# Decoder layer on one core: row order of the stacked operands, a second set of cross-part buffers, and the place of the projection matmuls in a step

## The diff under test

Four things change. The stacked rows stand in another order: row by row with the three copies or parts beside each other, so that the outer dimension of a load's source is the 24 rows and not the 3 parts. This holds for the self loads, which were so far one transfer with an outer dimension of 3, and for the cross loads, which were six transfers of 24 rows per batch and become two of 72 rows. The three cross parts get two sets of buffers, used by turns, and the wait for the stores looks two jobs back. In a self step PE does the job's share at place "b" after `pv` and `turn`, no longer ahead of them.

```diff
     full, square = sb("full", [128, 2, GT]), sb("square", [128, 2, GT])
     rest = {"self": sb("rest_self", [128, 2, GT]), "cross": sb("rest_cross", [128, GT])}
     part = {"self": [sb(f"self_part{p}", [128, 2, GT], bf16) for p in range(PARTS)],
-            "cross": [sb(f"cross_part{p}", [128, 1, GT], bf16) for p in range(PARTS)]}
+            "cross": [[sb(f"cross_part{p}{s}", [128, 1, GT], bf16) for s in range(2)] for p in range(PARTS)]}
     nhigh, nmid, nrest, npart = sb("nhigh", [128, GT], bf16), sb("nmid", [128, GT], bf16), sb("nrest", [128, GT]), sb("npart", [128, GT], bf16)
 
     stat_done, aggr_done, log_done, rstd_done, xn_done = (sem(n) for n in ("stats", "aggr", "log", "rstd", "xn"))
...
                 eng.wait_ge(stored[K][g - 1], all_stored[K])
         else:
             n = cross_jobs.index((K, g))
-            if n:
-                other, before = cross_jobs[n - 1]
+            if n >= 2:
+                other, before = cross_jobs[n - 2]
                 eng.wait_ge(stored[other][before], all_stored[other])
+
+    def part_of(K, g, p):
+
+        return part["self"][p] if K == "self" else part["cross"][p][cross_jobs.index((K, g)) % 2]
 
     def context(sp, g):
 
...
                 dve.wait_ge(low_done[other], before + 1)
             dve.wait_ge(high_done[K], g + 1)
             dve.scalar_tensor_tensor(out=rest["cross"][:, :], in0=ps[:, SPARE_BANK, :], scalar=t["bk" if K == "ctx" else "bq"],
-                                     in1=part["cross"][0][:, 0, :], op0=ALU.add, op1=ALU.subtract).then_inc(rest_done[K], 1)
+                                     in1=part_of(K, g, 0)[:, 0, :], op0=ALU.add, op1=ALU.subtract).then_inc(rest_done[K], 1)
 
         def add_v(g):
             dve.wait_ge(v_ready["ctx"], g + 1)
...
         q, k = rows[b, 0, 0:QROWS, :, :], rows[b, 1, 0:QROWS, :, :]
         line = H * S
 
-        sp.dma_start(qrows[s][0:PROD, :, :], bass.AP(rows.tensor, q.offset, [[0, PARTS], [line, QROWS], [1, line]])).then_inc(rows_in[s], 16)
+        sp.dma_start(qrows[s][0:PROD, :, :], bass.AP(rows.tensor, q.offset, [[line, QROWS], [0, PARTS], [1, line]])).then_inc(rows_in[s], 16)
         for copy in range(2):
             sp.dma_start(krows[s][0:PROD, copy, :, :],
-                         bass.AP(rows.tensor, k.offset, [[HD * line, PARTS], [line, QROWS], [1, line]])).then_inc(rows_in[s], 16)
+                         bass.AP(rows.tensor, k.offset, [[line, QROWS], [HD * line, PARTS], [1, line]])).then_inc(rows_in[s], 16)
         sp.dma_start(qrows[s][PROD:KR, :, :], rows[b, 0, QROWS:QROWS + NRM, :, :]).then_inc(rows_in[s], 16)
         sp.dma_start(krows[s][PROD:KR, 1, :, :], rows[b, 1, (2 * PARTS - 1) * HD:(2 * PARTS - 1) * HD + NRM, :, :]).then_inc(rows_in[s], 16)
 
...
             taken("a")
             scores(u)
             turn_on(u - 5)
-            taken("b")
             pv(u - 4)
             turn(u - 3)
+            taken("b")
         return step
 
     def scalar(act):
...
         if b % GB == 0:
             sp.wait_ge(*t["stored"]["ctx"][b // GB])
             sp.wait_ge(*t["stored"]["xq"][b // GB])
-        for r in range(PARTS):
-            q0 = r * QROWS
-            sp.dma_start(qrows[s][q0:q0 + QROWS, :, :], t["rows_cross"][b, 0, 0:QROWS, :, :]).then_inc(rows_in[s], 16)
-            sp.dma_start(krows[s][q0:q0 + QROWS, 0, :, :], t["rows_cross"][b, 1, r * HD:r * HD + QROWS, :, :]).then_inc(rows_in[s], 16)
+        rows, line = t["rows_cross"], H * S
+        q, k = rows[b, 0, 0:QROWS, :, :], rows[b, 1, 0:QROWS, :, :]
+        sp.dma_start(qrows[s][0:PROD, :, :], bass.AP(rows.tensor, q.offset, [[line, QROWS], [0, PARTS], [1, line]])).then_inc(rows_in[s], 16)
+        sp.dma_start(krows[s][0:PROD, 0, :, :], bass.AP(rows.tensor, k.offset, [[line, QROWS], [HD * line, PARTS], [1, line]])).then_inc(rows_in[s], 16)
 
     def sync(sp):
         def step(c, taken):
```

More of the change, by code:

```diff
@@ L297, in project @@
     ways = {"self": 2, "ctx": 1, "xq": 1}
-    home = {"self": "self", "ctx": "cross", "xq": "cross"}
     cross_jobs = [(K, g) for K, g in JOBS if K != "self"]
@@ L385, in store @@
         def store(K, g):
-            rows, sides, parts = rows_of[K], sides_of[K], part[home[K]]
+            rows, sides = rows_of[K], sides_of[K]
             for p, done in enumerate((high_done, middle_done, low_done)):
@@ L389, in store @@
                     sp.wait_ge(done[K], ways[K] * g + n + 1)
-                    src = parts[p][:, n, :].rearrange("p (b s) -> p b s", b=GB)
+                    src = part_of(K, g, p)[:, n, :].rearrange("p (b s) -> p b s", b=GB)
                     for slot in (p, p + PARTS) if s == 1 and copied[p] else (p,):
@@ L570, in middle @@
             r = rest["self"][:, n, :] if K == "self" else rest["cross"][:, :]
-            act.activation(part[home[K]][1][:, n, :], r, ACT.Copy).then_inc(middle_done[K], 1)
+            act.activation(part_of(K, g, 1)[:, n, :], r, ACT.Copy).then_inc(middle_done[K], 1)
         def high_norms(g):
@@ L588, in high @@
                 act.wait_ge(q_ready[K], g + 1)
-                act.activation(part["cross"][0][:, 0, :], ps[:, SPARE_BANK, :], ACT.Identity, bias=t["bk" if K == "ctx" else "bq"]).then_inc(high_done[K], 1)
+                act.activation(part_of(K, g, 0)[:, 0, :], ps[:, SPARE_BANK, :], ACT.Identity, bias=t["bk" if K == "ctx" else "bq"]).then_inc(high_done[K], 1)
                 return
@@ L609, in low @@
             r = rest["self"][:, n, :] if K == "self" else rest["cross"][:, :]
-            pool.tensor_tensor(part[home[K]][2][:, n, :], r, part[home[K]][1][:, n, :], ALU.subtract).then_inc(low_done[K], 1)
+            pool.tensor_tensor(part_of(K, g, 2)[:, n, :], r, part_of(K, g, 1)[:, n, :], ALU.subtract).then_inc(low_done[K], 1)
         def bias_x(g):
@@ L1087, in attend_cross @@
     ln_stats, ln_aggr, ln_log, ln_rstd, ln_done, hmax_done = (sem(n) for n in ("ln_stats", "ln_aggr", "ln_log", "ln_rstd", "ln_done", "hmax"))
-    per_batch = 6 * 16
+    per_batch = 2 * 16
     def make_band(dve):
```

## What the kernel has to compute

```python
# self attention: rotary q, k; score by dot product and distance
dist2 = qn[..., None] + kn[..., None, :] - 2.0 * qk
scores = where(causal, qk * qk / (dist2 + EPS) * scale, big_neg)
x = x + (softmax(scores) @ v).reshape(b, s, d) @ Wo          # q, k, v from layernorm(x)
# cross attention: keys and values from ctx_1024, mask |i - j| <= 64
scores = where(local_mask, q @ k.T / sqrt(8), -inf)
x = x + (softmax(scores) @ v) @ Wo + bo                      # q from layernorm(x)
# feed-forward with 4-bit weights and 16-bit activations, quantised and restored
x = x + o @ lpbq_dequant(w_down).T
```

## The kernel as it stood

| what | before |
|---|---|
| median of 3 runs | 521.15 us (521.12 to 523.35) |
| the profiled execution's own time | 517.85 us |
| its span in the trace | 515.8 us |
| PE busy (matmuls) | 320.4 us, 62% |
| DVE busy | 315.8 us, 61% |
| ACT busy | 251.2 us, 49% |
| POOL busy | 178.3 us, 35% |
| mean granted clock of TensorE | 0.778 of full speed |
| first score matmul of a self step | 44.4 us |
| first score matmul of the last self step | 278.4 us |
| first score matmul of cross attention | 286.1 us |

### Profiler output for the unedited kernel

One profiled execution on the slowest core, in us unless ns is written; L12 is line 12 of the kernel. 1 busy time (PEld: TensorE's weight loads), 2 busy tenths in 40 slices (PEclk: granted clock), 3 DMA queues, 4 the chain that ended last, 5 costly groups with the idle time before them and its releaser, 6 DMA issues. The chain is left out here.

```text
span 515.8 us, 8903 instructions
## 1 busy us (share of the span) xinstructions
PE 320.4 (62%) x3096; PEld 216.5 (42%) x3096; DVE 315.8 (61%) x697; ACT 251.2 (49%) x466; POOL 178.3 (35%) x179
## 2 busy tenths in 40 slices
PE   0653573768387743732726678969999976931037
PEld 0322342555255531621515455636666654410037
DVE  7561652776466652331727648767988863688982
ACT  1334453675567530703537246545777764692230
POOL 7332635654665460622617102112711120122200
PEclk9975566778777776575857699999999997985559
DMA  7231341224122424130233113435434200000002
GB/s 248 80 89 79 105 110 78 81 98 119 79 80 97 117 88 115 52 104 26 64 93 91 23 47 80 112 79 144 116 90 101 52 3 0 0 0 0 0 1 81
DMA packets 49163, 38.94 MB, mean 76 GB/s; under 512 B 37312, under 2 KB 42304, under 8 KB 49120
## 3 DMA queue, kind: packets, MB, share of 16 engines
q1 hardware_dynamic: 49120, 38.39, 25.7%
HBM read 28.15 MB, written 10.22 MB: 74 GB/s over the span
## 5 line engine op out<-in xcount | busy, mean ns | idle before, releaser
L963 POOL TENSOR_TENSOR S_score<-S_score,S_recip 128x768 f32<-128x768 f32 x32 | 58.0, 1814 | 122.0 <-ACT S_recip L919 121.7
L809 PE MATMUL banks<-S_krows,S_qrows 78*128 78x128 bf16 x128 | 16.9, 274 | 62.3 <-DMA S_krows<-rows_self 38.8
L973 POOL TENSOR_SCALAR_AFFINE_SELECT S_score<-S_score 64x512 f32<-64x512 f32 x64 | 42.5, 664 | 6.9 <-POOL S_score L963 0.2
L1317 DVE TENSOR_REDUCE C_rowmax<-banks 128x4 f32<-128x512 f32 x64 | 43.9, 685 | 1.2 <-PE banks L1153 0.3
L1167 PE MATMUL banks<-early,S_recip 128*128 128x128 f32 x256 | 42.4, 289 | 1.5 <-ACT S_oT L934 1.3
L1239 ACT ACTIVATE C_probT<-banks 128x512 f32<-128x512 f32 x64 | 38.2, 597 | 8.0 <-PE banks L1167 6.8
L809 PEld LDWEIGHTS banks<-S_krows,S_qrows 78*128 78x128 bf16 x128 | 12.0, 124 | 67.6 <-DMA S_krows<-rows_self 40.8
L1231 ACT ACTIVATE S_recip<-banks,C_rowmax 128x128 f32<-128x128 f32 x64 | 23.7, 371 | 32.1 <-DVE S_recip L1326 32.0
L1025 DVE RECIPROCAL S_rden<-banks 128x16 f32<-128x16 f32 x16 | 4.1, 258 | 57.3 <-PE banks L872 57.3
L905 ACT ACTIVATE S_recip<-banks,eps_scaled 128x768 f32<-128x768 f32 x32 | 28.7, 898 | 20.0 <-PE banks L818 19.7
L872 PE MATMUL banks<-early,S_oT 128*128 128x128 f32 x32 | 8.2, 345 | 48.7 <-ACT S_oT L934 48.7
(11 more groups left out here) (170 smaller groups left out, 879.6 us busy)
## 6 DMA issues: line engine op xcount, KB each, us to landing
S_krows<-rows_self SPq DMA_DIRECT2D x32, 288.0 KB
S_qrows<-rows_self SPq DMA_DIRECT2D x16, 288.0 KB
S_qrows<-rows_cross SPq DMA_DIRECT2D x48, 96.0 KB
S_krows<-rows_cross SPq DMA_DIRECT2D x48, 96.0 KB
rows_self<-P_self_part SPq DMA_DIRECT2D x32, 128.0 KB, 2.6
rows_cross<-P_cross_part SPq DMA_DIRECT2D x32, 128.0 KB, 3.5
x_sb<-in_x SPq DMA_DIRECT2D x4, 256.0 KB, 6.2
context<-in_ctxT SPq DMA_DIRECT2D x4, 256.0 KB, 4.4
```

The lines of the kernel that those rows point to most:

```text
L809: nc.tensor.matmul(p_s[:, A_LO, i, :, :], qrows[s][:, h, :], krows[s][:, :, h, 0:HALF], start=True, stop=True)
L963: pool.tensor_tensor(s, s, recip[:, n % 2, :, :, :], ALU.mult).then_inc(mul_done, 1)
L973: pool.affine_select(out=part, in_=part, compare_op=ALU.is_ge, fill=MASKED, base=0, pattern=[[0, 2 * PAIRS], [-1, HALF]], channel_multipli ...
L1317: dve.tensor_reduce(rowmax[n % 2][:, :], p_s[n % 2][:, :, :], AX.X, ALU.max).then_inc(max_done, 1)
```

## Forecast, written ahead of the run

The prediction took two DMA waits in the self steps, where no engine is full, as the bound. Its sum was 521 - 38 (second buffer set) - 20 (faster loads) - 7 (order, clock) + 4 (new waits) = 460 us, range 438 to 486.

## Timing with the edit

Faster: a run takes 13.5% less time than it did.

| what | before | after |
|---|---|---|
| median | 521.13 us (520.2 to 523.35) | 451.72 us (447.26 to 452.75) |
| ratio, 95% interval | 1 | 0.8646 [0.8582, 0.8711] |
| span of the profiled execution | 515.8 us | 450.2 us |
| first score matmul of a self step | 44.4 us | 37.2 us |
| first score matmul of the last self step | 278.4 us | 211.7 us |

The kernel is 69.4 us faster. The two profiled executions lie 65.6 us apart, since that of the kernel before (517.85 us) was quicker than the median. At the first matmul of cross attention (286.4 us; the 286.1 us in the table of before is the weight load ahead of it) the two traces are already 65.9 us apart: all of it is won ahead of the cross steps, 7.2 us before the first self step and 59.5 us within the self steps, less 0.8 us that is lost between the last self step and cross attention.

A forecast was written before the change was run, and what follows sets the result against it.

The forecast's parts named there:

- Two DMA waits stand on the path in turn: Self steps, no engine full: PE waits 38.8 us for loaded rows, ACT 39.9 us for the last cross job's stores.
- Both come from the loads: Self loads alone use about three DMA engines, 83 GB/s; with 24 rows outside, 11 us becomes 5 and queued stores land earlier.
- The second buffer set takes away 38 us of ACT's wait: Self steps: two sets of cross part buffers remove nearly all of ACT's 39.9 us wait for stores, 38 us.
- faster loads half of PE's wait, 20 us: Self steps: about half of PE's 38.8 us wait for loaded rows goes, 20 us.
- the loads that meet stores: Self loads that meet stores; with the start, where stores and load follow each other, they keep what is left of PE's wait.
- A step without a long wait takes 6.0 us: Self steps: 31 such steps take 186 us, 48 us less than now, a bound for the clock and order of before.
- the four steps behind the 6.0 us: Self steps without a long wait before the change, from 144.78 to 168.78 us, giving 6.0 us each.
- Values (`pv`) and transposes (`turn`) ahead of the projections, and a higher clock, bring 7 us: Self steps: that order frees ACT sooner, and shorter stalls raise PE's clock; 7 us for both.
- 4 us for new waits: Amount given back in the sum for waits that the change newly creates, 4 us.
- Little in the cross steps: Cross steps: little change expected; no size given.
- The two cures were taken at 58 us: Self steps: the second buffer set's 38 us of ACT's wait and the faster loads' 20 us of PE's wait.
- a gain of 3 us (7 less 4): Rest of the change: 7 us gained by order and clock, less 4 us given back for new waits.

## Looking back

### Why the prediction came out right, and which term was wrong

The main cause of the gain is the outer dimension of the self loads. With 3 parts outside, a load kept 0.19 to 0.21 of the DMA engines busy at 76 to 83 GB/s; with 24 rows outside, 0.71 to 0.79 at 223 to 248 GB/s. That row order alone, on the kernel before, took 463.06 us against 521.94 us for the kernel before measured beside it, 58.9 us of the 69.4. That the outer dimension does this is shown, not argued: loads cut into pieces of 24 rows in the old order gave the time of the change (450.25 us) at a share of 0.69 to 0.78, and the same pieces with an outer dimension of 8 fell to about 0.41.

The time, 451.72 us, lies in the range of 438 to 486 us, 8.3 us below the forecast of 460. Point by point:

- *Two DMA waits stand on the path in turn, 38.8 us of PE for rows and 39.9 us of ACT for stores.* Right. With both cured and the projections left ahead of `pv` the kernel took 442.65 us, 78.6 us less than before; the two waits together were 78.7 us. That the two numbers meet so closely is partly chance, since 3.3 us of PE's wait remained and the granted clock moved as well.
- *Both come from the loads, which use about three engines.* Right, and more fully than the sum made of it: the row order alone took PE's wait from 38.8 to 3.2 us and ACT's in the self steps from 39.9 to 16.5 us, although the buffers were still a single set.
- *The second buffer set takes away 38 us of ACT's wait, and faster loads half of PE's wait, 20 us.* The split is the step that failed, on the side of the loads. The half of PE's wait was mis-sized: 35.5 us of the 38.8 went, all but one wait at the start, and the loads that meet stores, for which the other half was kept, made PE wait no more. With the old row order put back in the kernel after, the time rose by 43.1 us. The second set cures its wait even with slow loads: in that run, at 494.77 us, no wait for stores was left. On top of fast loads it was worth 9.9 us with the projections last (461.64 with one set, 451.72 with two), and up to 20.4 us with the projections ahead of `pv` (463.06 to 442.65; the joined cross loads, not tried alone, are in that difference). The two cures overlap in ACT's wait, so what each is worth depends on which comes first.
- *A step without a long wait takes 6.0 us, so no more than 48 us can be won in the self steps at the clock and order of before.* Passed: a step took 5.63 us, and 59.5 us were won. The clock does not explain it: the four steps behind the 6.0 us ran at a granted clock of 0.78, the self steps after the change at 0.75. Those four steps had waits of their own; what they would take without them stays open.
- *Values (`pv`) and transposes (`turn`) ahead of the projections, and a higher clock, bring 7 us.* The sign of the first is wrong. With the projections back ahead of `pv` and all else of the change kept, the kernel took 442.65 us: this part costs 9.1 us. The prediction looked at what `pv` would gain from coming earlier and not at what it waits for: ACT's exponentials. Projections ahead fill that wait; moved last they leave PE waiting there (15.9 us for exponentials against 4.9) and hand ACT the cross products later (it waits 15.2 against 8.0 us). Part of this is only moved: PE waits 26.7 us for the copied attention output against 36.6, and in all it is idle 49.0 us in the self steps against 42.6. Which of these waits sets the 9.1 us was not shown. The granted clock over the self steps did rise, from 0.68 (44 to 279 us) to 0.75 (40 to 212 us); what that brought by itself was not separated.
- *4 us for new waits.* Too little: `pv`'s wait for exponentials and ACT's wait for the cross products came to 31.1 us, against 12.9 us with projections ahead, part of it hidden.
- *Little in the cross steps.* Right: from the first to the last cross score matmul took 128.0 us before and 126.8 us after. The joining of six cross loads into two was not tried alone.

So the forecast came near partly by luck, because two errors stood against each other. The two cures were taken at 58 us and brought 78.6 us with the projections left ahead, 20.6 us more; the rest of the change was taken as a gain of 3 us (7 less 4) and cost 9.1 us, 12.1 us the other way. Together they leave 8.5 us, and the time came out 8.3 us lower.

### What to carry to other kernels

Read a transfer's DMA share against sixteenths: here a load alone that sat at 0.19 to 0.21 had an outer dimension of 3, and the cure was another outer dimension. The share can also lie below its sixteenths: an outer dimension of 8 gave about 0.41. Waits of different engines, for loads here and for stores there, can have one cause, here loads that shared SP with the stores, so their cures are not to be added up as if they were separate. Before work is moved behind an instruction, look at what that instruction waits for: work ahead of a wait can be done while the engine would wait anyway, and here moving it behind cost 9.1 us.

### What the runs showed of the hardware

- The issue of a DMA can itself be held up. With loads on about three engines a single issue of a key load took SP up to 4.48 us (median 0.69) and one of a store up to 5.32 us (median 0.53); in the kernel after, with loads on about twelve, the longest were 0.77 and 1.45 us. The row order alone does it: changed in the kernel before it gave 0.77 and 1.56 us, put back in the kernel after 4.89 and 5.33 us. A narrow spread so costs time on the issuing engine, too.
- More engines did not give proportionally more: 76 to 83 GB/s at a share of about 0.2, 223 to 248 GB/s at 0.71 to 0.79 with 72 rows per transfer, but 143 to 164 GB/s at 0.69 to 0.78 with 24 rows per transfer, and 133 to 145 GB/s at about 0.41 with the outer dimension of such a transfer at 8. The times of these three kernels with faster loads lie close together all the same: 451.72, 450.25 and 454.13 us.
